# Squared lengths spread over all rows by transfers through a DRAM line, with the slots and the engines' orders laid anew

### Which function is being tuned?

```python
h = _L0_tok_ref(x, W, b)                      # 32 images x 441 tokens x 256
xn = _layernorm(h)                            # (x - m) / sqrt(v + eps)
x2 = jnp.sum(xn * xn, axis=-1)
d2 = x2[:, :, None] + x2[:, None, :] - 2.0 * jnp.einsum('bnc,bmc->bnm', xn, xn)
d2 = d2 + big * jnp.eye(N)
_, idx = jax.lax.top_k(-d2, 32)               # the mask of the attention
...
dots = jnp.where(adj, q @ k.T * SCALE, -inf)
h = h + softmax(dots) @ v @ Wout + bout       # 8 heads
h = h + slice_attention(_layernorm(h))        # 8 heads, 64 slices
```

### What does the change do?

The squared lengths (times 256) are no longer put on diagonals. GpSimd scales the 128 x 4 tile x2row itself, right behind the root of G (before, the squares came later in its order); SyncE then sends the four columns of x2row by four transfers to one line of 512 floats in DRAM, and one transfer reads 441 of them back to all 128 partitions of x2. Gone are GpSimd's product with the identity, the fp32 product and its slot in the front ring (21 slots become 20), and ScalarE's copy. VectorE waits for the transfer's semaphore instead of the copy's. Beside that the orders of SyncE, TensorE, ScalarE, VectorE and GpSimd are laid anew; VectorE's first Gram tile of an image goes from the head of the turn to the end of the turn before.

```diff
-        front_slots = [("F", "x2", 0), ("F", "gram", 0), ("F", "gram", 1), ("B", "k", 2), ("B", "v", 0),
...
+        front_slots = [("F", "gram", 0), ("F", "gram", 1), ("B", "k", 2), ("B", "v", 0), ("B", "v", 1),
...
+            def line_x2(G):
+                if G.back(1).exists():
+                    sp.wait_ge(x2_spread, G.back(1).count(16, 16))
+                sp.wait_ge(x2_placed, G.count(1, 1))
+                take_wait()
+                for t in T4:
+                    sp.dma_start(x2line[0:1, cols_of(t)], x2row[:, t:t + 1]).then_inc(x2_lined, 16)
+
+            def spread_x2(G):
+                if G.back(1).exists():
+                    sp.wait_ge(*front.gone("gram", G.back(1), NT - 1))
+                sp.wait_ge(x2_lined, G.count(16 * NT, 16 * NT))
+                take_wait()
+                sp.dma_start(x2[:, 0:TOKENS], x2line[0:1, 0:TOKENS].to_broadcast([P, TOKENS])).then_inc(x2_spread, 16)
...
                 if Z is not None:
                     turn_sw(Z, 0)
+                if A is not None:
+                    turn_probs(A, 11)
+                if F is not None:
+                    line_x2(F)
+                if Z is not None:
                     turn_sw(Z, 1)
-                if A is not None:
-                    turn_probs(A, 11)
-                if Z is not None:
-                    turn_sw(Z, 2)
                 if F is not None:
                     turn_z(F)
+                    spread_x2(F)
...
-            def norms(turn, F):
-                pe.wait_ge(x2_placed, F.count(1, 1))
-                bank_ = empty(front, "x2", 0, turn)
-                mm(bank_[:, 0:NP], width_s[:], x2diag[:, :, :].rearrange("p t n -> p (t n)")[:, 0:NP],
-                   start=True, stop=True).then_inc(front.full_of("x2"), 1)
...
                 if F is not None:
-                    norms(turn, F)
                     gram(turn, F, 0)
                     gram(turn, F, 1)
...
-            def norms(turn, F):
-                act.wait_ge(*front.holds("x2", F, 0))
-                if F.back(1).exists():
-                    act.wait_ge(*front.gone("gram", F.back(1), NT - 1))
-                A_(x2[:, 0:TOKENS], front.bank_of("x2", 0, F)[:, 0:TOKENS], ACT.Copy).then_inc(front.free_of("x2"), 1)
...
             def gram(turn, F, t):
                 if t == 0:
-                    dve.wait_ge(*front.gone("x2", F, 0))
+                    dve.wait_ge(x2_spread, F.count(16, 16))
...
-                if G.back(1).exists():
-                    pool.wait_ge(*front.holds("x2", G.back(1), 0))
-                G_.tensor_tensor(x2diag[:], identf_s[:].unsqueeze(1).to_broadcast([P, NT, P]),
-                                 x2row[:].unsqueeze(2).to_broadcast([P, NT, P]), ALU.mult).then_inc(x2_placed, 1)
+                G_.tensor_tensor(x2row[:], x2row[:], width_s[:], ALU.mult).then_inc(x2_placed, 1)
...
                 if A is not None:
                     tokens(turn, A)
+                if G is not None:
+                    gram(turn, G, 0)
+                if F is not None:
+                    recips(F, 1)
```

More of the change, by code:

```diff
@@ L187, in build @@
         diag2_s = sb("diag2_s", [P, HALF], bf16)
-        width_s = sb("width_s", [P, P])
+        width_s = sb("width_s", [P, NT])
         half_s = sb("half_s", [P, NT])
@@ L215, in build @@
         zT_h, zT_l = [x[:, 0, :, :] for x in zT], [x[:, 1, :, :] for x in zT]
-        x2diag = sb("x2diag", [P, NT, P])
+        x2line = nc.dram_tensor("x2line", (1, NT * P), fp32, kind="Internal").ap()
         x2 = sb("x2", [P, NP])
@@ L340, in build @@
         x2_placed = sem("x2_placed")
+        x2_lined = sem("x2_lined")
+        x2_spread = sem("x2_spread")
         q_high = sem("q_high")
@@ L477, in body @@
                     turn_sw(Z, 0)
-                    turn_sw(Z, 1)
                 if A is not None:
                     turn_probs(A, 11)
+                if F is not None:
+                    line_x2(F)
                 if Z is not None:
-                    turn_sw(Z, 2)
+                    turn_sw(Z, 1)
                 if F is not None:
                     turn_z(F)
+                    spread_x2(F)
                 if A is not None:
@@ L489, in body @@
                     load(G, 0)
+                if Z is not None:
+                    turn_sw(Z, 2)
                 if B is not None:
                     turn_probs(B, 0)
[L492 to L496, removed]
                 if Z is not None:
@@ L499, in body @@
                 if B is not None:
+                    turn_probs(B, 1)
+                    turn_probs(B, 2)
                     turn_probs(B, 3)
                     turn_probs(B, 4)
+                if G is not None:
+                    load(G, 1)
+                if Z is not None:
+                    store(Z)
+                if B is not None:
                     turn_probs(B, 5)
@@ L509, in body @@
                     turn_z2(A)
-                if Z is not None:
-                    store(Z)
                 if B is not None:
@@ L794, in body @@
                     token_scores(turn, Z)
+                if B is not None:
+                    score_step(B, 4)
                 if A is not None:
@@ L798, in body @@
                     vals(turn, B, 0)
-                    score_step(B, 4)
                 if Z is not None:
@@ L808, in body @@
                     score_step(B, 6)
+                    vals(turn, B, 2)
                 if Z is not None:
                     mixes(turn, Z, 0)
-                if B is not None:
-                    vals(turn, B, 2)
-                if Z is not None:
                     mixes(turn, Z, 1)
@@ L842, in body @@
                     gram(turn, F, 2)
+                    gram(turn, F, 3)
                 if B is not None:
                     score_step(B, 10)
-                if F is not None:
-                    gram(turn, F, 3)
-                if B is not None:
                     pv(turn, B, 1)
@@ L865, in body @@
                     tok(turn, G, 3)
-                if B is not None:
-                    score_step(B, 13)
+                if F is not None:
+                    qk(turn, F, "k", 1)
                 if A is not None:
@@ L870, in body @@
                     fxs(turn, A, 1)
-                if F is not None:
-                    qk(turn, F, "k", 1)
-                if A is not None:
-                    fxs(turn, A, 2)
+                if B is not None:
+                    score_step(B, 13)
                 if F is not None:
@@ L877, in body @@
                 if A is not None:
+                    fxs(turn, A, 2)
                     fxs(turn, A, 3)
@@ L1030, in body @@
                 Z, A, B, F, G = turn.roles()
-                if B is not None:
-                    high_q(B, 1)
                 if F is not None:
@@ L1054, in body @@
                     token_cols(turn, Z)
-                if B is not None:
-                    high_k(B, 2)
-                if Z is not None:
                     token_q(turn, Z)
@@ L1063, in body @@
                     token_exp(Z)
+                if B is not None:
+                    high_k(B, 2)
                 if A is not None:
@@ L1067, in body @@
                     high_probs(B, 2)
-                    exps(B, 3)
                 if Z is not None:
@@ L1072, in body @@
                     high_v(turn, B, 0)
+                    exps(B, 3)
+                    high_v(turn, B, 1)
                 if Z is not None:
@@ L1075, in body @@
                 if B is not None:
-                    high_v(turn, B, 1)
                     high_probs(B, 3)
-                    exps(B, 4)
                     high_v(turn, B, 2)
@@ L1083, in body @@
                 if B is not None:
+                    exps(B, 4)
                     high_q(B, 3)
+                    exps(B, 5)
                     high_probs(B, 4)
-                    exps(B, 5)
                     high_k(B, 3)
+                    high_v(turn, B, 3)
                     exps(B, 6)
-                    high_v(turn, B, 3)
                     high_probs(B, 5)
@@ L1097, in body @@
                 if B is not None:
+                    high_out(B, 0)
                     high_probs(B, 7)
+                    exps(B, 8)
                 if A is not None:
@@ L1101, in body @@
                 if B is not None:
-                    exps(B, 8)
-                    high_out(B, 0)
                     exps(B, 9)
@@ L1111, in body @@
                 if B is not None:
+                    high_probs(B, 10)
                     exps(B, 11)
-                    high_probs(B, 10)
                 if A is not None:
@@ L1119, in body @@
                 if B is not None:
+                    exps(B, 12)
+                if A is not None:
+                    logit_exp(A, 2)
+                if B is not None:
                     high_probs(B, 11)
                 if A is not None:
-                    logit_exp(A, 2)
                     logit_exp(A, 3)
```

(85 more changed lines are left out.)

### What did one profiled run look like?

One profiled execution on the slowest core, in us unless ns is written; L12 is line 12 of the kernel. 1 busy time (PEld: TensorE's weight loads), 2 busy tenths in 40 slices (PEclk: granted clock), 3 DMA queues, 4 the chain that ended last, 5 costly groups with the idle time before them and its releaser, 6 DMA issues. The chain is left out here.

```text
span 2856.1 us, 62271 instructions
## 1 busy us (share of the span) xinstructions
PE 2657.9 (93%) x18466; PEld 1587.0 (56%) x18466; DVE 2418.7 (85%) x6701; ACT 1957.8 (69%) x4293; POOL 2225.4 (78%) x2596
## 2 busy tenths in 40 slices
PE   3799999999999999999999999999999999999875
PEld 2445555555555565555556555555555555655443
DVE  3888989888898988889988889898888989888742
ACT  1477777677777767777777777776777777777642
POOL 1488888888888888888888888888888888888752
PEclk8899999999999999999999999999999999999987
DMA  3477777777777777787788777768868777876641
GB/s 121 88 146 137 143 140 130 144 138 129 143 143 136 133 143 135 128 147 144 129 139 142 132 140 143 138 131 144 140 126 145 144 136 132 146 133 117 125 88 35
DMA packets 1362193, 376.67 MB, mean 132 GB/s; under 512 B 1271584, under 2 KB 1360448, under 8 KB 1361856
## 3 DMA queue, kind: packets, MB, share of 16 engines
q1 hardware_dynamic: 1361856, 372.68, 71.6%
HBM read 56.07 MB, written 14.45 MB: 25 GB/s over the span
## 5 line engine op out<-in xcount | busy, mean ns | idle before, releaser
L1604 POOL TENSOR_TENSOR probs<-en,probs 128x448 f16<-128x448 f32 x896 | 953.1, 1083 | 144.9 <-ACT probs L924 141.1
L913 ACT ACTIVATE sm<-sm,nmx 128x448 f32<-128x448 f32 x896 | 587.6, 658 | 224.7 <-DVE nmx L1228 224.4
L1598 POOL TENSOR_SCALAR en<-sm,rec 128x448 f32<-128x448 f32 x896 | 574.3, 653 | 186.2 <-DVE rec L1235 182.4
L924 ACT ACTIVATE probs<-sm,rec 128x448 f16<-128x448 f32 x896 | 552.5, 659 | 80.7 <-DMA probsT<-probs 36.8
L1228 DVE CUSTOM_DVE_ANT_0 sm<-scores,mask 128x448 f32<-128x448 f32 x896 | 520.5, 618 | 47.3 <-ACT probs L924 41.4
L628 PE MATMUL front<-wtok_s,patches 128*128 128x256 f32 x1536 | 361.0, 385 | 12.8 <-DVE bias_rows L1151 11.0
L628 PEld LDWEIGHTS front<-wtok_s,patches 128*128 128x128 f32 x1536 | 288.2, 191 | 79.1 <-issue 22.6
L1311 DVE MATCH_REPLACE8 score<-top,score 128x448 f32<-128x448 f32 x512 | 307.9, 608 | 0.4
L1309 DVE MAX8 top<-score 128x8 f32<-128x448 f32 x512 | 292.1, 611 | 1.2
L618 PE MATMUL rest<-probsT,v_h 128*64 128x448 f16 x2048 | 242.7, 359 | 0.1
L553 PE MATMUL front<-zT,wqkv_h 128*128 128x448 f16 x512 | 182.5, 356 | 11.1 <-DVE k_l L1151 8.3
(11 more groups left out here) (209 smaller groups left out, 7468.4 us busy)
## 6 DMA issues: line engine op xcount, KB each, us to landing
patches<-xt SPq DMA_DIRECT2D x96, 384.0 KB, 4.0
probsT<-probs SPq DMA_TRANSPOSE x1024, 3.3
patches<-xt SPq DMA_DIRECT2D x64, 192.0 KB, 3.4
out<-res SPq DMA_DIRECT2D x32, 384.0 KB
swT<-sw_hl SPq DMA_TRANSPOSE x128, 3.2
out<-res SPq DMA_DIRECT2D x32, 57.0 KB
probsT<-wqkv SPq DMA_DIRECT2D x1, 1024.0 KB, 6.1
probsT<-wout SPq DMA_DIRECT2D x2, 512.0 KB, 7.5
```

The costliest lines, as they stand in the source:

```text
L913: A_(sm[n][:], sm[n][:], ACT.Exp, scale=-1.0, bias=nmx[:, n:n + 1], accum_out=den[:, n:n + 1]).then_inc(exp_done, 1)
L924: A_(probs[n][:, 0, 0:NP], sm[n][:], ACT.Copy, scale=rec[:, n:n + 1]).then_inc(high_done, 1)
L1598: G_.tensor_scalar(en[j][:], sm[n][:], rec[:, n:n + 1], 1.0, ALU.mult, ALU.mult)\
L1604: G_.tensor_tensor(probs[n][:, 1, 0:NP], en[j][:], probs[n][:, 0, 0:NP], ALU.subtract)\
```

### What were the times without the change?

| what | value |
|---|---|
| median of 3 runs | 2854.86 us (2852.55 to 2861.79) |
| the profiled execution | 2857.86 us, its span 2856.1 us |
| TensorE busy | 2657.9 us, 93% of the span |
| VectorE, GpSimd, ScalarE busy | 2418.7, 2225.4, 1957.8 us (85%, 78%, 69%) |
| granted TensorE clock | 0.98 mean, 1.00 between 400 and 2400 us |
| transfers, share of the 16 engines | 71.6% |

### What was expected?

TensorE was taken to set the pace: 32 x 0.85 = 27 us off 2855 gives 2828 us, and a few tenths of its idle time from the new orders put the likeliest time at 2825 us, between 2800 and 2854.

### What happened to the run time?

Run time went down by 0.66%.

| kernel | median us | against before, 95% interval |
|---|---|---|
| before (5 runs beside it) | 2852.89 | 1 |
| changed | 2835.57 (2832.35 to 2839.90, 5 runs) | 0.9934 [0.9915, 0.9953] |

The kernel is 0.66% faster by the ratio of all runs (19 us), 17 us by the medians. The forecast was 27 us from one product plus a little from the orders.

What follows compares the result with a forecast made beforehand.

Steps and rivals of the forecast that it cites:

- What leaves TensorE shortens the turn: Whole turn: TensorE, busy 1943.9 of 2000 us, sets the pace; work leaving GpSimd and ScalarE is only slack.
- The product was worth 0.85 us a turn, 27 us in all.: Ahead of the first Gram product on TensorE: removing the fp32 product takes out 0.85 us a turn, 32 x 0.85 = 27 us.
- The wait for q_l's bank, which was not to come back: First Gram's weights waiting for q_l's bank, 0.44 us within the 0.85; should not return there with one slot fewer.
- The new orders can win a few tenths of a turn: TensorE's idle time, 2.3 us of an 84 us turn: new orders win a few tenths of it; likeliest time 2825 us.
- The transfers add little traffic: Line and spread transfers: little added traffic, but a chain of line, its landing, spread, its landing.
- the wait that the prediction feared: SyncE's spread waits for the line, delaying transposes; late x2 stops TensorE 2 us a turn: 2892 us; chance of slower 0.12.
- Two steps of 3.4 to 4.4 us, about 8 us: Chain from line to landed spread: two transfer steps, about 8 us; VectorE should still find x2 in place.

### Why the prediction came out as it did

The kernel became faster as forecast, 2835.57 us inside the range of 2800 to 2854, but most of the reason given for it was wrong: that the time lies near the forecast of 2825 us is luck. The measured steps, each the difference of two kernels (the last one was timed beside another set of runs of before, 2852.9 instead of 2854.2 us):

| step | us of the whole | us of a turn |
|---|---|---|
| new orders alone, old route kept | 2854.2 to 2814.7: -39.5 | 83.96 to 82.50: -1.46 |
| fp32 product, slot, copy and GpSimd's product gone | to 2794.2: -20.6 | to 81.64: -0.86 |
| the spread, one transfer of 220.5 KB an image | to 2796.1: +1.9 | to 81.73: +0.09 |
| the line, 512 packets of 4 bytes an image | to 2835.6: +39.5 | to 82.96: +1.23 |

**Main cause.** The new orders made the kernel faster, not the new way of spreading the lengths. With the new orders and the old diagonal, product and copy the kernel took 2814.7 us, 21 us less than the full change; with the new route in the old orders it took 2889.2 us, 35 us more than before. The full change lies between, at 2835.6. In the new orders the route costs less than in the old (21 against 35 us); why was not tried.

**"What leaves TensorE shortens the turn"** held in kind. TensorE was busy for 1943.9 of 2000 us, and with the product gone the turn did get shorter, but by about half of what left TensorE at that place.

**The product was worth 0.85 us a turn, 27 us in all.** The number came out for a turn, the working did not. It was read from the starts on the timeline, from the product's start to the next product's start, in the old orders. In the new orders, with both transfers taken out, the turn was 0.86 us shorter than with the product. But there the product stood with a wait of 1.19 us behind it, for the bank that q_l is read from, so that the place gave 1.6 us a turn; other waits of TensorE took about half of it back (3.8 us before, 16.5 after, between 400 and 2400 us). The wait for q_l's bank, which was not to come back, came back in part, ahead of the second Gram tile: 9.0 us in 23 times. That 0.86 agrees with 0.85 is thus in part chance, and the product was not taken out alone in the old orders. Over the whole kernel it was 20.6 us and not 27: the five turns in which the pipeline fills don't give the full amount. By the sixth z transpose the kernel without transfers stood at 409.1 us and the one with the product at 407.0.

**"The new orders can win a few tenths of a turn"** is the step that failed first. They won 1.46 us of 83.96. The trace of before had the larger part in plain sight: the waits of TensorE between 400 and 2400 us held 35.4 us in 24 turns for oT_l, 11.1 for attn and 7.8 for hX, 2.3 us a turn together. These are waits that came once in each turn at the same place. With the new orders and the old route all three were gone, and one of 1.2 us a turn, for the bank that q_l is read from, had come in their place: TensorE's idle time fell from 56.1 to 33.5 us in 2000, 0.97 us of a turn. The other 0.5 us were busy time of TensorE, for which no cause was found. Which of the many moves did it was not tried.

**"The transfers add little traffic"** is the step that failed second, and the larger error. By bytes it is true: 222.5 KB an image, and the 220.5 KB of the spread cost 2 us in all. But a column of x2row is one float in each of 128 partitions, so the four transfers to the line are 512 packets of 4 bytes. With the same four transfers read from one partition, a few packets with the same bytes, the kernel took 2793.1 us against 2835.6. SyncE's wait for the line's landing, ahead of the spread, went with the packets (33.1 us between 400 and 2400 us), so what it cost the transposes behind it is not told apart. The small packets took about 0.094 us of an engine each, 3.3 us of all 16 engines for each image, in a kernel whose engines were already busy for 0.76 of the time.

The Trainium skill's page "DMA: Bandwidth & Descriptors", section "Why small descriptors are slow (HBM only)", gives a fixed cost for every packet and for every descriptor's metadata. The runs agree in kind: the cost followed the packets, not the bytes (0.094 us of an engine for a packet of 4 bytes).

**Where that cost landed.** Not in the wait that the prediction feared. It looked for the danger in SyncE's queue, but in the transposes behind the spread's wait for the line and in a late x2 that would stop TensorE. In the changed kernel VectorE waited for x2 only 1.7 us between 400 and 2400 us. What was late was the z transpose, issued two places behind the line and ahead of that wait: it landed after 6.4 us at the median instead of 4.4, and after 8.6 at the longest. In the kernel before there were 3.3 us of slack for it (issued at 1247.23, 4.4 us to land, the Gram product at 1254.94). Without the fp32 product and in the new orders the Gram product could begin earlier, in the turn shown at 1253.17 for an issue at 1247.30: 1.5 us of slack at 4.4 us, and none at 6.4. TensorE waited for it for 19.9 us in 15 of 24 turns, against 1.1 without the line; its whole idle time in the stretch was 50.8 us against 27.6. That difference of 23.2 us is most of the line's cost there, 24 x 1.23 = 29.5 us. The lower clock is some more: three windows of 20 us stand at 0.91, 0.93 and 0.99 in place of 1.00, about 3.4 us, and none does without the line. The last 3 us are not placed. Some 9 us of the whole were lost before the sixth turn: the sixth z transpose was issued at 416.8 us, without the line at 407.9.

The same page of the Trainium skill, "DMA: Bandwidth & Descriptors", section "Queues, rings and completion order", says that on each DMA engine descriptors are consumed in ring order. This agrees with a transpose that is late behind small packets; the run that put the line behind the z transpose had z back at 4.3 us.

**"Two steps of 3.4 to 4.4 us, about 8 us"** was too short. The time from issue to landing was taken from a 4 KB load into the chip (3.4 us) and from the z transpose (4.4). With the line behind the z transpose, writing it took about 10 us until the spread could be issued (1282.32 to 1292.61 us), with another 4.7 for the spread; in the changed kernel it was 1241.65 to 1252.21 and 4.2. The changed kernel hides this chain because the line goes out before z is issued; with the line issued behind the z transpose the kernel took 3102.9 us.

**The fall of the two errors.** The orders, put at 3 us, were underrated by about 36 us; the line's cost, put at nothing, was 39.5. They nearly cancel, and that is luck. What is left of the miss of 10.6 us against 2825 is mainly the product, 20.6 us for 27, and the spread's 2. The range held the time; the sum behind it was wrong in two large terms.

### What carries over to other kernels?

Cost a small transfer by its packets, not its bytes: one element from each partition is one packet per partition, and what is behind it in the queue pays, above all a transfer that the bounding engine waits for. When a change has two halves, new data flow and new orders, run each half alone; here the half that looked like the point of the change cost 21 us and the half that looked like housekeeping won 39. And before a term for "the new orders" is set, list the bounding engine's waits that come once in every turn. Here their sum was 2.3 us a turn, and the new orders won 1.5; it is a guide to the size and not a bound, for new waits come and busy time moved too.

### What did the runs show of the hardware?

- A transfer of 128 single floats, one from each partition, to DRAM counted 144 packets and cost the transfer engines about 0.094 us of one engine for each. Four such transfers could be followed by the transfer that waits for them about 10 us after their issue, beside other traffic at a share near 0.8.
- A broadcast of 441 floats from DRAM to 128 partitions (220.5 KB written) took 4.2 us from issue to landing and cost the kernel 2 us in 32 images, within the spread of the runs.
- Pauses of 2.75 and 2.16 us of a TensorE that had been busy were followed, about 1 us after their end, by some 3 us at the lower clock level (granted clock 0.51 in the first): spacing of 448-column products 0.37 instead of 0.19 us. Three pauses of 2.09 to 2.39 us were not. With pauses of 7.6 us in every turn the granted clock was 0.95 over the stretch.
